# A sixth seven-product piece in each pair, with the projection and the sums moved forward

**Trace summary.** How to read it: one execution, slowest core, us unless ns; L and a number is a source line. 1 busy time by engine, 2 the same in 40 slices (tenths; PEclk the granted TensorE clock), 3 DMA queues, 4 the chain that set the end, 5 groups by cost and what they waited for, 6 DMA issues and landing times.

```text
span 378.0 us, 4230 instructions
## 1 busy us (share of the span) xinstructions
PE 367.4 (97%) x1707; PEld 305.6 (81%) x1707; DVE 303.1 (80%) x337; ACT 196.1 (52%) x180; POOL 0.2 (0%) x4
## 2 busy tenths in 40 slices
PE   8999999999999999999999999999999999999991
PEld 4878888888898888888889888888889888887990
DVE  4779799989967996968974999695995799679274
ACT  4676667744433579546423459656252356934012
POOL 0000000000000000000000000000000000000000
PEclk9999999999999999999999999999999999999996
DMA  7999775578573466785843546869466435792002
GB/s 218 398 413 374 319 260 170 212 261 310 215 272 138 141 222 201 251 342 206 323 159 132 194 196 222 251 238 397 153 216 246 140 142 218 218 344 107 2 0 111
DMA packets 18867, 84.42 MB, mean 223 GB/s; under 512 B 2208, under 2 KB 2720, under 8 KB 10656
## 3 DMA queue, kind: packets, MB, share of 16 engines
q1 hardware_dynamic: 17696, 79.70, 58.5%
q10 hardware_dynamic: 1152, 4.46, 2.9%
HBM read 79.95 MB, written 4.19 MB: 223 GB/s over the span
## 4 chain that ended last, share of the span: by engine, by line
PE 89%; DVE 4%; DMA 3%; SPq 2%; ACT 1%; issue 1%; ACTq 0%; DVEq 0%
PE banks L640 83%; PE banks L710 5%; DMA adj_raw<-adj_cols 3%; PE banks L745 2%; SPq L222 2%; DVE adj_lo L418 1%; DVE z L460 1%; ACT adj_hi L271 1%; SPq L208 0%; ACT rows_x L319 0%; DVE rows_x L621 0%; DVE stats L513 0%; DVE shared L469 0%; DVE shared L464 0%; DVE shared L474 0%
## 5 line engine op out<-in xcount | busy, mean ns | idle before, releaser
L418 DVE TENSOR_TENSOR adj_lo<-adj_raw,adj_hi 128x2048 fp32r<-128x2048 f32 x61 | 138.9, 2288 | 35.7 <-ACT adj_hi L276 19.5
L640 PE MATMUL banks<-adj_hi,x_hi 128*128 128x512 f32 (+1 forms) x415 | 159.7, 385 | 1.4 <-DVE adj_lo L418 1.4
L640 PE MATMUL banks<-adj_lo,x_hi 128*128 128x512 f32 (+1 forms) x415 | 158.9, 383 | 0.0
L640 PE MATMUL banks<-adj_hi,x_lo 128*128 128x512 f32 (+1 forms) x415 | 158.9, 383 | 0.0
L271 ACT ACTIVATE adj_hi<-adj_raw 128x2048 fp32r<-128x2048 f32 x44 | 84.0, 1915 | 58.4 <-PE banks L640 42.6
L640 PEld LDWEIGHTS banks<-adj_hi,x_hi 128*128 128x128 f32 x415 | 78.0, 188 | 17.6 <-issue 1.2
L640 PEld LDWEIGHTS banks<-adj_hi,x_lo 128*128 128x128 f32 x415 | 78.0, 188 | 15.3
L640 PEld LDWEIGHTS banks<-adj_lo,x_hi 128*128 128x128 f32 x415 | 78.0, 188 | 15.1
L273 ACT ACTIVATE adj_hi<-adj_raw 128x1024 fp32r<-128x1024 f32 x17 | 18.0, 1060 | 38.4 <-PE banks L640 36.0
L423 DVE TENSOR_TENSOR adj_lo<-adj_sum,adj_hi 128x1536 fp32r<-128x1536 f32 x17 | 29.8, 1752 | 8.7 <-ACT adj_hi L279 8.7
L279 ACT ACTIVATE adj_hi<-adj_sum 128x1536 fp32r<-128x1536 f32 x17 | 25.3, 1486 | 16.6 <-PE banks L710 11.1
(11 more groups left out here) (67 smaller groups left out, 270.6 us busy)
## 6 DMA issues: line engine op xcount, KB each, us to landing
adj_raw<-adj_cols SPq DMA_DIRECT2D x61, 1024.0 KB, 4.9
rows_x<-x_rows SPq DMA_DIRECT2D x31, 256.0 KB, 6.9
z<-x_cols SPq DMA_DIRECT2D x16, 256.0 KB, 5.1
adj_raw<-adj_cols SPq DMA_DIRECT2D x12, 256.0 KB, 6.8
out<-rows_x ACTq DMA_DIRECT2D x3, 1024.0 KB, 8.4
out<-rows_x ACTq DMA_DIRECT2D x1, 512.0 KB, 2.6
out<-rows_x ACTq DMA_DIRECT2D x2, 256.0 KB, 2.0
rows_x<-x_rows ACTq DMA_DIRECT2D x2, 128.0 KB, 4.5
```

The source lines that it names most:

```text
L418: nc.vector.tensor_tensor(adj_lo[:, s, :, :], adj_raw[:, n % RAW, :, :], adj_hi[:, s, :, :].bitcast(F32), ALU.subtract).then_inc(lo_made, 1)
L640: mm = nc.tensor.matmul(ps, wp, ap[:, s, b, cols], start=(first and i == 0), stop=(last and i == 2))
```

**Old kernel.**

| what | value |
|---|---|
| median of three runs | 380.09 us |
| the profiled execution's own time | 379.77 us |
| its span | 378.0 us |
| PE (TensorE matmul) busy | 367.4 us, 97%, 1707 matmuls |
| DVE (VectorE) busy | 303.1 us, 80% |
| ACT (ScalarE) busy | 196.1 us, 52% |
| PE waiting for DVE's adj_lo, line 418 | 1.4 us in 2 waits, the longest 0.8 |
| HBM traffic | 223 GB/s over the span |

**Reference program.**

```python
def reference(x, adj, t, weight):      # x 4096x256, adj 4096x4096, weight 256x256, float32
    support = x @ weight
    y = (1.0 - t[0]) * support + t[0] * (adj @ support)
    return _layernorm(x + y, axis=-1)
```

**Change tried.** Piece 3 becomes a seven-product piece in pairs 1, 2 and 3, beside the four or five that they had; pair 0 keeps three, but forms the sums of x for piece 3. The projection comes behind piece 1 and not 2, the sums with x behind piece 3 and not 5, and the steps of the normalization two pieces earlier. The drain's temporaries, which had a buffer of 4 KB a partition, lie in the buffer of the adj sums, and the x sums get one of their own of 2 KB.

```diff
-FORMED = (5, 7, 9, 11, 13)
-SEVEN = ((9, 11, 13), FORMED, FORMED, (5, 7, 9, 11))
+FORMED = (3, 5, 7, 9, 11, 13)
+SEVEN = ((9, 11, 13), FORMED, FORMED, (3, 5, 7, 9, 11))
...
-Z_AT = 2
-SUM_AT = 5
-STATS_AT = 6
-VAR_AT = 7
-RSTD_AT = 8
-NORM_AT = 9
+Z_AT = 1
+SUM_AT = 3
+STATS_AT = 4
+VAR_AT = 5
+RSTD_AT = 6
+NORM_AT = 7
...
-        shared = sb("shared", [P, 2, COLS])
-        f_raw = shared[:, 0, :].rearrange("p (a b) -> p a b", a=4)
+        f_raw = sb("f_raw", [P, 4, P])
+        shared = adj_sum
...
             def form_sums(q, k):
...
                     dve.wait_ge(lo_made, LO[SEVENS[SUMS[q, k] - 2]])
+                if q > 0 and k == SEVEN[q][0]:
+                    dve.wait_ge(v_made, q)
```

More of the change, by code:

```diff
@@ L291, in f_high @@
                 act.wait_ge(f_made, f + 1)
-                nc.scalar.activation(f_hi[:, f, :, :], f_raw, ACT.Copy).then_inc(f_hi_made, 1)
+                nc.scalar.activation(f_hi[:, f, :, :], f_raw[:, :, :], ACT.Copy).then_inc(f_hi_made, 1)
             def z_high(q):
@@ L450, in f_low @@
                 dve.wait_ge(f_hi_made, f + 1)
-                nc.vector.tensor_tensor(f_lo[:, f, :, :], f_raw, f_hi[:, f, :, :].bitcast(F32),
+                nc.vector.tensor_tensor(f_lo[:, f, :, :], f_raw[:, :, :], f_hi[:, f, :, :].bitcast(F32),
                                         ALU.subtract).then_inc(f_lo_made, 1)
```

**Outcome.** New time over old: 0.9946, so faster.

| | before | after |
|---|---|---|
| median of the runs | 380.01 us (6 runs) | 378.23 us (6 runs, 377.5 to 378.76) |
| ratio to before, 95% interval | | 0.9946 (0.9933 to 0.996) |
| profiled execution's own time, span | 379.77, 378.0 us | 377.67, 375.9 us |
| TensorE matmuls, busy | 1707, 367.4 us | 1698, 365.5 us |
| VectorE busy | 303.1 us, 80% | 317.2 us, 84% |

The ratio stands for 2.05 us (380.01 x 0.0054; the interval, 1.5 to 2.5 us); the difference of the two medians is 1.78 us, and of the two spans 2.1 us. The kernel became faster, by about half a per cent.

What follows compares the result with a forecast made beforehand. The prediction took TensorE's gapless stream of matmuls to bound the kernel wherever the change acts. Nine matmuls fewer, 9 x 0.227 = 2.04 us, gave 380.09 - 2.04 = 378.05 us, range 377.6 to 378.9.

Steps and rivals of the forecast that it cites:

- The main cause: TensorE's stream in pairs 1 to 3: nine matmuls fewer, 9 x 0.227 = 2.04 us, all on the path.
- VectorE's added work in pairs 1 to 3: Sums and a split, 4.4 us more a pair, under 15 us in all; matters only if TensorE runs dry.
- the walk: Pair 1's new front, step by step: sums with x end near 112.2, some 5 us before piece 3 needs the banks.
- the sum: Whole kernel: 380.09 - 2.04 = 378.05 us, with only the nine matmuls counted.
- the thinnest point: Pair 1's front: the thinnest margin found was piece 6, about 2.5 us.
- The step that failed: Pair 0: extra x sums come ahead of piece 3's split, where VectorE idled 3.24 us, so should be hidden.
- The end of pair 3: End of pair 3: keeps its waits, 2.04 us earlier.
- The way to a slower kernel: VectorE late in each pair, TensorE stands about 1.2 us three times: 381.65 us; slower by over 0.2% had chance 0.05.

**Why the prediction was right.**

The forecast was 378.05 us in a range of 377.6 to 378.9; the kernel took 378.23 us, 0.9946 of before (0.9933 to 0.996).

**The main cause.** Three matmuls fewer, one product of piece 3, in each of pairs 1 to 3, out of a stream on TensorE that has no gaps. From projection to projection the kernel took 89.42 us and takes 88.74, 0.68 us less, which is 3 x 0.2268 us. Three pairs make 2.04 us; the ratio says 2.05 (1.5 to 2.5). When the nine matmuls were put back and all else of the change stayed, the time was 380.11 us, 1.0004 of the kernel before.

**Moving the projection and the sums gives nothing in TensorE's stream by itself.** So it was forecast: the projections were to be moved, not shortened. With everything moved and no sixth piece the period was again 89.42 us. That kernel took 379.55 us, 0.9986 of before (0.9976 to 0.9997), about 0.5 us less; in its trace that lies wholly at the start of pair 0, where the split of piece 3 began at 20.63 us and not at 21.15, behind a transfer. What made the transfer earlier isn't shown. The changed kernel began that split at 21.05 us, so little of this is in its own trace.

**VectorE's added work in pairs 1 to 3 is hidden.** Its busy time rose from 303.1 to 317.2 us (forecast: under 15 us more), and neither the two periods between projections nor pair 3's 225 matmuls in 51.04 us contain a wait of TensorE. The duration of a split, which the walk used, is 2.29 us for 2,048 elements and 0.69 for 512; the Trainium skill ("VectorE: DVE Perf Modes", section "The TRN2 errata") has (N + 151)/0.96 ns for an fp32 `tensor_tensor`, 2,291 and 691 ns, and the trace agrees.

**The walk had two slips that didn't reach the sum.** The forecast followed the front of pair 1 step by step. It took piece 15 of pair 0 to end near 95.0 us, where VectorE's first step on z began in the trace of before. But that step stood in VectorE's order behind the split of pair 1's piece 2, and with the projection at 108.85 us, 72 matmuls after piece 15, that piece ended near 92.5. The projection began at 103.71 us, not near 105.8. The error moved both engines alike and left the room between them. And it called piece 6 the thinnest point, with 2.5 us; there it was 3.0, and the thinnest was piece 10, with 2.3 us, where the walk hadn't gone.

**The step that failed is pair 0.** The x sums for piece 3 (1.9 us of VectorE's work on blocks of x, done once, in pair 0) were taken as hidden, because VectorE idled 3.24 us just ahead of the split of piece 3. They didn't delay that split. But TensorE ran dry at piece 12, near 71 us, and from the first matmul of piece 3 to the projection its 351 matmuls took 80.22 us, where they took 79.81 with everything moved and no x sums: 0.4 us that the sum put at nothing. With only these x sums added to the kernel that had everything moved, they took 80.70 us, 0.9 us more, and the time was 1.0005 of before (0.9995 to 1.0016) where it had been 0.9986. VectorE did have gaps after piece 3 (0.45, 0.70 and 1.76 us), but they were waits for transfers, or for ScalarE's copies behind them. The transfer of piece 9 let it go on 21.75 us after it had begun piece 3, and 21.14 us after it in the kernel before, and from there to piece 12 it had no gap to catch up in. Why the transfers landed later isn't shown.

**The end of pair 3 was missed too.** It was forecast to keep its waits, only earlier. VectorE's first step behind ScalarE's copy there began 0.13 us after it, and 0.48 us after it before the change: 0.35 us gained, on the path. The cause isn't shown; all five kernels that form these x sums, the changed one among them, have the short wait, and the two that don't have the long one.

**Part of the hit is luck.** The two spans differ by 2.1 us: 2.04 us of matmuls, 0.1 us at the start, 0.4 us lost in pair 0 and 0.35 us gained at the end of pair 3. The last two aren't in the sum, and they cancel.

**The way to a slower kernel was real, but not where the change stands.** The forecast's strongest rival was VectorE coming late in each pair. With the projection put back behind piece 2 it happens: TensorE waited 0.8 us a pair for the sums with x and 7.2 us in all for late splits, and the kernel took 388.29 us. With the projection where the change has it, 4.3 us more of vector work in each pair lengthened the two periods by 0.95 and 0.59 us, and the kernel took 381.52 us. So the room that the change leaves VectorE is smaller than 4.3 us a pair; its thinnest point was found at 2.3 us.

**What to carry to other kernels.**

Where one engine's stream has no gaps, work taken out of it is worth its spacing in the stream (0.2268 us a matmul here, not the 0.385 us that the trace gives as its duration), and the question is only whether the engines that feed it have room at every step. Walk that room through a whole period and through the buffers' transfers, not just to the next piece: with more vector work, a split that ended 3 us later came back at TensorE two pieces on, through a 6.00 us load. And an idle gap on the feeding engine, 3.24 us here, isn't enough to call new work hidden: look also at whether the engine can catch up between there and the place where the main engine's room is thinnest.

**What was not expected of the hardware.**

A stream of weight loads and matmuls of 512 fp32r columns goes at 83.67/369 = 226.8 ns a matmul at the full granted clock (1.00, 2.4 GHz, from 114.60 to 198.27 us of the kernel before). The Trainium skill ("TensorE: Matmul & The Clock Gate", section "Back-to-back issue gap") gives about 216 ns as the gap of an isolated matmul of this size, and about 131 ns in a sustained stream; the first is 5% under this trace, and the second doesn't hold here, so the measured spacing decides. An estimate from that section's 131 ns would make the nine matmuls worth 1.2 us; the runs show 2.0 to 2.2.
